# Four value tiles made in the pair that first reads them, and three instead of four in each pair before

**Trace summary.** How to read it: one execution, slowest core, us unless ns; L and a number is a source line. 1 busy time by engine, 2 the same in 40 slices (tenths; PEclk the granted TensorE clock), 3 DMA queues, 4 the chain that set the end, 5 groups by cost and what they waited for, 6 DMA issues and landing times.

```text
span 625.7 us, 14456 instructions; the slowest of 8 cores (622.9 to 625.7 us)
## 1 busy us (share of the span) xinstructions
PE 588.3 (94%) x4744; PEld 262.8 (42%) x4744; DVE 336.4 (54%) x645; ACT 405.0 (65%) x486; POOL 144.8 (23%) x227
## 2 busy tenths in 40 slices
PE   0599999999999999899999999999999999999996
PEld 0244444444444444444444444444444444444443
DVE  2567354535545454455354555668995934656206
ACT  2687678687787778688887894467047546451360
POOL 4000521211210220322213211253420802605200
PEclk9999999999999999999999999999999999999999
DMA  8864852161131331352525314981895501501103
GB/s 182 198 215 148 118 79 69 33 78 29 44 70 31 56 55 34 53 85 56 90 52 77 69 42 139 175 187 23 128 155 85 167 36 15 188 2 68 68 0 135
DMA packets 61559, 55.25 MB, mean 88 GB/s; under 512 B 39472, under 2 KB 49712, under 8 KB 61488
## 3 DMA queue, kind: packets, MB, share of 16 engines
q1 hardware_dynamic: 51840, 38.57, 23.3%
q0 software_dynamic: 9216, 14.68, 18.2%
q10 hardware_dynamic: 432, 1.08, 0.5%
HBM read 44.08 MB, written 8.39 MB: 84 GB/s over the span
## 4 chain that ended last, share of the span: by engine, by line
PE 83%; DMA 5%; DVE 4%; issue 3%; ACT 3%; SPq 1%; POOL 0%; DVEq 0%; ACTq 0%; POOLq 0%
PE psP L293 15%; PE psO L354 13%; PE psS L347 12%; PE psS L457 7%; PE psS L473 6%; PE psP L317 6%; PE psO L465 4%; PE psS L465 4%; PE psP L301 4%; DMA ax<-x 4%; PE psS L301 3%; PE psO L473 2%; PE psO L457 2%; ACT er L559 2%; DMA swp<-qraw 2%
## 5 line engine op out<-in xcount | busy, mean ns | idle before, releaser
L559 ACT ACTIVATE er<-psS 128x1024 bf16<-128x1024 f32 (+1 forms) x288 | 274.1, 977 | 82.6 <-PE psS L347 59.8
L868 POOL TENSOR_SCALAR_AFFINE_SELECT em<-er 128x256 bf16<-128x256 bf16 x128 | 54.8, 446 | 258.3 <-ACT er L559 234.9
L347 PE MATMUL psS<-qt,kt 64*128 64x512 bf16 (+3 forms) x640 | 109.0, 353 | 4.8 <-ACT er L559 1.7
L354 PE MATMUL psO<-vsb,er 128*128 128x65 bf16 x1920 | 107.0, 194 | 3.0 <-DVE aoi L686 3.0
L354 PEld LDWEIGHTS psO<-vsb,er 128*128 128x128 bf16 x1920 | 77.5, 97 | 50.1 <-issue 46.1
L627 DVE CAST qraw<-psP 128x512 bf16<-128x512 f32 x64 | 44.1, 689 | 70.7 <-PE psP L293 70.7
L293 PE MATMUL psP<-h1t,wq 128*128 128x512 bf16 x256 | 73.0, 379 | 0.0
L347 PEld LDWEIGHTS psS<-qt,kt 64*128 64x128 bf16 x640 | 29.0, 93 | 104.3 <-issue 102.1
L293 PE MATMUL psP<-h1t,wk 128*128 128x512 bf16 x256 | 71.0, 379 | 1.1 <-DVE vsb L706 1.0
L895 POOL TENSOR_TENSOR ax<-ax,vtmp 128x512 f32<-128x512 f32 x24 | 40.2, 1707 | 82.2 <-DVE vtmp L823 82.2
L579 ACT ACTIVATE rsb<-psS 128x512 bf16<-128x512 f32 x24 | 14.3, 596 | 59.7 <-PE psS L457 56.7
(11 more groups left out here) (83 smaller groups left out, 662.1 us busy)
## 6 DMA issues: line engine op xcount, KB each, us to landing
ax<-x SPq DMA_DIRECT2D x16, 512.0 KB, 8.1
swp<-qraw SPq DMA_DIRECT2D x256, 32.0 KB, 1.9
out<-ax SPq DMA_DIRECT2D x16, 512.0 KB, 2.9
xri<-x SPq DMA_DIRECT2D x9, 512.0 KB, 5.1
wvsb<-wv POOLq DMA_DIRECT2D x16, 128.0 KB, 7.7
wk<-wk POOLq DMA_DIRECT2D x8, 256.0 KB, 4.9
wq<-wq POOLq DMA_DIRECT2D x8, 256.0 KB, 5.8
wosb<-wo POOLq DMA_DIRECT2D x8, 256.0 KB, 4.7
```

What stands on the lines that cost most here:

```text
L347: ins = t.matmul(psS[n % 2][:, 512 * h + c0:512 * h + c0 + 512 - r0], kt[p % 2][64 * h:64 * h + 64, 128 * J:128 * J + 128], qt[p % 2][64 * ...
L354: return t.matmul(psO[:, 512 * h + 65 * b:512 * h + 65 * b + 65], weights, vsb[:, 1040 * J + 130 * p + 64 * h:1040 * J + 130 * p + 64 * h ...
L559: a.activation(er[n % 4][:, :].rearrange("p (a b) -> p a b", a=2)[:, :, 0:w], psS[n % 2][:, :].rearrange("p (a b) -> p a b", a=2)[:, :, 0: ...
L868: g.affine_select(em[d][:, :].rearrange("p (a b) -> p a b", a=2), er[n % 4][:, :].rearrange("p (a b) -> p a b", a=2)[:, :, c0:c0 + 128], [ ...
```

**Old kernel.**

| | before |
|---|---|
| median of 3 runs | 628.71 us (626.8 to 628.84) |
| the profiled execution's own time | 627.29 us |
| its span, slowest core (all cores) | 625.7 us (622.9 to 625.7) |
| TensorE busy with matmuls | 588.3 us, 94% |
| ScalarE busy | 405.0 us, 65% |
| VectorE busy | 336.4 us, 54% |
| GpSimd busy | 144.8 us, 23% |
| granted TensorE clock, mean of each core | 0.998 to 1.0 |

**Reference program.**

```python
# per core: x is 2048 x 1024, H = 16 heads of 64
h = layernorm(x)
q, k, v = rope(h @ Wq), rope(h @ Wk), h @ Wv          # split into 16 heads
attn = softmax(causal(q @ k.T / 8))                   # per head, 2048 x 2048
x = x + (attn @ v) @ Wo + bo
h = layernorm(x)
hp = h shifted down by one row (first row zero)
xr = mu_r * h + (1 - mu_r) * hp
xk = mu_k * h + (1 - mu_k) * hp
x = x + sigmoid(xr @ W_r.T) * (square(relu(xk @ W_k.T)) @ W_v.T)
```

**Change tried.** Pairs 0 to 3 make three value tiles each (0 to 11) instead of four; pair 4 makes tiles 12 to 15 itself, between its own two last projections and those of pair 5. The fillers of these five pairs are spread anew over the steps: 88 matmuls in each of pairs 0 to 3 (96 before) and 96 in pair 4 (64 before). TensorE's wait at the start of pair 4 is for value tile 11 instead of 15, and a wait for tile 15 stands at step 21 of pair 4, where the unit begins that reads tiles 12 to 15. Two rotations that pair 4 prepares come one or two steps earlier. The first three loads of output weights move from units 16, 19, 20 to 19, 20, 21 (unit 16 is the first of pair 4, unit 21 the second of pair 5).

```diff
     if _p < 4:
-        late = [("v", 4 * _p + i, 1) for i in range(4)]
-        FILLERS.append(own + late[:1] + ahead[:2] + late[1:2] + ahead[2:4] + late[2:3] + ahead[4:] + late[3:])
-        MATMULS.append([4, 2, 2] + [6, 1, 1, 2, 2, 2, 2] + [4, 2, 2, 2, 3, 3, 2, 3, 3, 3, 3]
-                       + [4, 2, 2, 2, 2, 3, 3, 2, 3, 3, 3, 3, 3, 3, 4])
+        late = [("v", 3 * _p + i, 1) for i in range(3)]
+        FILLERS.append(own + late[:1] + ahead[:2] + late[1:2] + ahead[2:4] + late[2:3] + ahead[4:])
+        MATMULS.append([4, 2, 2] + [6, 1, 1, 2, 2, 2, 2] + [4, 2, 2, 2, 3, 3, 2, 3, 3, 2, 3]
+                       + [3, 2, 2, 2, 2, 3, 2, 2, 2, 3, 2, 2, 3, 2, 3])
+        AFTER.append({})
+    elif _p == 4:
+        FILLERS.append(own + [("v", tt, 1) for tt in range(12, 16)] + ahead)
+        MATMULS.append([4, 2, 2] + [6, 1, 1, 3, 3, 2, 3] + [5, 3, 3, 3, 3, 4, 2, 3, 3, 2, 3]
+                       + [4, 2, 2, 2, 2, 3, 3, 2, 3, 3, 2, 2, 2, 2, 1])
         AFTER.append({})
     elif _p < NP - 1:
...
-            ROTATE_AT[_n + (7 if (_n + 7) % SP in (3, 9, 20, 35) else 6)] = _user[1:]
+            ROTATE_AT[_n + (5 if _n // SP == 4 and _user[2] in (2, 3) else 7 if (_n + 7) % SP in (3, 9, 20, 35) else 6)] = _user[1:]
...
-                if n == SP * 4:
-                    t.wait_ge(s_pev, SLOT["v", 15, 1] + 1)
+                if n in (SP * 4, SP * 4 + 21):
+                    t.wait_ge(s_pev, SLOT["v", 11 if n == SP * 4 else 15, 1] + 1)
...
-            WO_AT = (16, 19, 20, 23, 24, 25, 26, 27)
+            WO_AT = (19, 20, 21, 23, 24, 25, 26, 27)
```

**Effect.** The kernel needs nearly the same time, 0.41% less.

| | before | changed |
|---|---|---|
| median of 6 runs | 628.26 us | 625.24 us |
| ratio to before, 95% interval | | 0.9959 (0.9946 to 0.9973) |
| span of the slowest core (all cores) | 625.7 us (622.9 to 625.7) | 623.5 us (620.9 to 623.5) |

The ratio is that of the fast runs: one of the six runs of the changed kernel took 651.87 us, with a lower granted clock (0.943 to 0.976) on the cores of one die, and counts in its median alone. By the ratio the change is faster by 0.41%, which is 2.6 us of 628.3, between 1.7 and 3.4 us.

The account below looks back on a forecast made before the run. TensorE was taken to set the pace in pairs 0 to 3, while sparser pairs leave it idle. Terms -6.9 - 1.0 + 5.2 = -2.7 us, plus 0.5 us lost in pair 5, net -2.2 us: 626.5 us, between 624.8 and 628.8 us.

Parts of the forecast that it names:

- Early pairs lose 1.72 us each: Pairs 0 to 3, kept full by TensorE: 8 fillers fewer at 0.215 us save 1.72 us each, 6.9 us over four.
- Pair 4 takes what a full pair took, 44.5 us: Pair 4 with 96 fillers: from 39.29 us to pair 2's 44.50 us, 5.2 us given back.
- The wait of 1.0 us goes: Opening of pair 4: the wait for VectorE's copy of value tile 15 disappears, saving 1.0 us.
- Pair 5 loses 0.5 us to the extra load of output weights: Pair 5: a load moved beside two weight loads, where a half-swap stood on the chain, costs an estimated 0.5 us.
- the prediction's own path: Pair 5: the moved output-weight load costs 0.5 us where a half-swap took 5.72 us and stood on the chain.
- The feared case: Pair 5: swap grows by 5.7 us, its rotation delays the scores one for one, time 631.7 us; slower given 0.10.

**Why the prediction was right.**

The forecast was 626.5 us, 2.2 us faster; measured were 625.24 us in the median and a ratio of 0.9959, 2.6 us faster (1.7 to 3.4).

**The main cause.** The change adds and removes no matmul; what it wins is time in which TensorE did not get on, and it wins two pieces, 1.0 us and 1.8 us. One is TensorE's 1.0 us wait at the opening of pair 4 for the copy of value tile 15, which was the last work of pair 3. With only that wait moved to the step that needs the tile, pair 3 went from 45.54 to 44.53 us and no other pair moved by more than 0.07 us in the mean of the cores; with a wait of that kind put back into the changed kernel, pair 3 grew by 1.23 us and that kernel was 0.17% faster than the kernel before, where the change is 0.41% faster. The other is that pair 4 takes the 32 matmuls for less than they cost in the early pairs: those lost 1.72 us for 8 matmuls each, 6.9 us over four, and pair 4 paid back 5.08 us in the mean of the cores.

By the traces these 1.8 us have three parts. TensorE's idle time in pair 4 fell by 1.0 us on cores that no rotation held up (on one core from 1.36 us of 39.23 to 0.29 us of 44.64). TensorE's busy time grew there by 6.5 us only (37.87 to 44.35 us), 0.4 us less than the early pairs gave up; why is open. And two cores had waited 1.4 and 1.9 us for a rotation in pair 4, which none does afterwards: 0.4 us in the mean. Whether that is due to the fuller pair or to the load of output weights that no longer stands at its start was not tried apart; in the run that moved the wait alone, where neither had changed, three cores waited there for 1.2 to 1.4 us.

**Early pairs lose 1.72 us each.** Right: 1.73, 1.72 and 1.72 us in pairs 0 to 2 (1.64 in the mean of pair 1, where one core was late), and pair 3 lost 2.74 us, the 1.72 and the wait. They stayed full: 42.51 of the 42.80 us of pair 3 are matmul time.

**Pair 4 takes what a full pair took, 44.5 us.** Right: 44.64 us on every core. The price against before is 5.08 us in the mean, not 5.2, since two cores had taken 40.5 and 41.0 us before.

**The wait of 1.0 us goes.** Right, 1.01 us by the run that moved it alone.

**Pair 5 loses 0.5 us to the extra load of output weights.** The mean of pair 5 did grow by 0.52 us, but mostly in another way than forecast, and that the size came out is in part luck. The prediction named the half-swap's DMA, slowed by a third load beside it. What every core of the changed kernel shows is a wait of 0.5 us for a causal mask: GpSimd issues the load ahead of the masks that TensorE waits for next, and the issue stands in GpSimd's timeline for 0.54 us. The Trainium skill's page "DMA: Bandwidth & Descriptors", section "SWDGE vs HWDGE vs iDMA", says that the descriptors of a DMA issued from GpSimd are computed by a GpSimd core; the 0.54 us for which the masks stood back agree with it. With the load moved to pair 4 this wait was gone on all eight cores and pair 5 took 39.15 us; a kernel that has the load, and is the same as the changed one from pair 4 on, took 39.53 us, the changed kernel 39.96 us. The kernel before, without the mask wait, had taken 39.44 us. So the load costs about 0.4 us in the one pair of traces and 0.8 us in the other, and against the kernel before the loss was 0.52 us in one execution and 0.09 us in another with the same loads.

The difference between these two executions is where the prediction's own path shows. In the changed kernel's trace the slowest of the four swap DMAs took 5.5 to 6.2 us to land on four cores, whose pair 5 took 40.2 to 40.8 us, and 4.4 to 5.1 us on the other four, which took 39.5 us; on the slowest core TensorE waited 1.2 us for the rotation behind the swap. But a third load does not make that slower swap each time: with the same three loads it took 4.8 us in the mean of the cores in the kernel with the wait put back, and 5.0 us with two loads (5.4 us in the kernel before, 5.2 us in the changed one). The feared case, a swap longer by 5.7 us, was far off.

**What the four tiles are worth one by one.** With only tile 15 moved, in the early steps of pair 4 and with no extra load in pair 5, pair 3 lost 2.74 us and pair 4 grew by 0.22 us in the mean (about 0.5 us against the cores that no rotation had held up): 2.5 us gained in these two pairs, the 1.0 us of the wait among them, and 0.9946 of the time before (0.9928 to 0.9964). By the ratio that is 3.4 us; the trace has the rest in pair 5, 0.46 us shorter than before, and in the front, which the change does not touch and which was 0.6 us shorter in that execution. The other three tiles save 3 x 1.72 = 5.2 us in the early pairs and cost 44.64 - 39.78 = 4.9 us in pair 4, which is a gain of about 0.3 us. Nearly the whole gain comes with the first tile. It was put where pair 4 had 0 or 1 filler in a step and idled for 1.18 us of 12.17 us, against 0.18 us in the 22.74 us behind them; that it would have cost more in the later steps was not tried. The intervals of the one-tile kernel, of the change (0.9946 to 0.9973) and of the change without the extra load in pair 5 (0.9957, 0.9940 to 0.9973) overlap, so that one tile is better than four is not shown.

**What stays open.** The part after pair 6 was 0.27 us longer in the changed kernel's trace and 0.04 us longer in the trace with the wait put back, which runs the same program there; this looks like scatter and was not tried. Why the wait put back was 1.2 us and not 1.0 is open too, and so is why the swap in pair 5 landed late on four cores in one execution only. No run moved the loads of output weights alone.

**What to carry to other kernels.**

When filler work is moved between stages, look first for the few steps where the engine idles (here 1.2 us in 12, found in windows) and put just so much work there: here one tile in such steps cost 0.2 to 0.5 us of the 1.7 us that it saved, and the three more cost 4.9 us of 5.2 us. A tile that is made last before a stage boundary and waited for at the boundary cost its copy in full here (1.0 us); the same wait at the step that reads the tile cost nothing that the traces show. When a load is moved, look at what its issuing engine has to do next: 0.54 us of issuing in front of a mask held TensorE for 0.5 us. And before one difference between two traces is taken for the price of an edit, compare all cores and a second execution: the same loads made pair 5 longer by 0.52 us in one and by 0.09 us in the other.

**What the runs showed of the hardware that was not expected.**

Issuing one more load on GpSimd took 0.54 us of its time ahead of the next masks, more than a mask itself (0.4 us), while the 32 KB swaps beside that load did not land later for it: the slowest of the four took 4.8 us in the mean of the cores with three loads issued around it (the kernel with the wait put back) and 5.0 us with two (the load moved to pair 4). And where pair 5 was longer on some cores than on others it was so in one profiled execution and not in another of the same loads: 40.2 to 40.8 us on four cores of the changed kernel, 39.5 us on seven of eight with the wait put back.
